# Constants, preparation and first attention in one program, by pairs of tiles, in an eight-core transformer kernel

**Trace summary.** How to read it: one execution, slowest core, us unless ns; L and a number is a source line. 1 busy time by engine, 2 the same in 40 slices (tenths; PEclk the granted TensorE clock), 3 DMA queues, 4 the chain that set the end, 5 groups by cost and what they waited for, 6 DMA issues and landing times. The chain is left out here.

```text
span 1003.6 us, 17418 instructions; the slowest of 8 cores (986.4 to 1003.6 us)
## 1 busy us (share of the span) xinstructions
PE 796.5 (79%) x6264; PEld 573.6 (57%) x6264; DVE 812.1 (81%) x1512; ACT 591.5 (59%) x1016; POOL 460.5 (46%) x314
## 2 busy tenths in 40 slices
PE   2878999999999999992465666655847696799995
PEld 0556888888888888871222232233426384455663
DVE  4949999999999999825999999992759765878885
ACT  2636777777777777521687888873835362334341
POOL 2608888888888888815899400001005102000000
PEclk9658999999999999855699999986988597999998
DMA  6800000100000000004222100000004100011101
GB/s 191 229 6 9 7 8 28 29 8 8 7 9 7 9 7 9 1 1 156 75 79 79 42 1 0 1 1 21 1 8 125 45 2 0 17 48 48 48 17 42
DMA packets 36927, 35.81 MB, mean 36 GB/s; under 512 B 12771, under 2 KB 33510, under 8 KB 36838
## 3 DMA queue, kind: packets, MB, share of 16 engines
q1 hardware_dynamic: 36646, 34.12, 11.4%
q0 software_dynamic: 192, 0.52, 0.2%
HBM read 24.15 MB, written 10.49 MB: 35 GB/s over the span
## 5 line engine op out<-in xcount | busy, mean ns | idle before, releaser
L467 POOL TENSOR_TENSOR attn_probs<-attn_probs,attn_fill 128x1024 f32<-128x1024 f32 x64 | 151.2, 2363 | 71.6 <-DVE attn_fill L653 71.6
L944 PE MATMUL psum<-w_gu,ffn_in_h 128*128 128x512 f16 x384 | 97.7, 394 | 63.1 <-ACT ffn_in_h L1028 46.0
L541 PE MATMUL psum<-values,attn_probs_t 128*128 128x34 f32 x1024 | 124.8, 279 | 0.6 <-DVE attn_heads_out L623 0.5
L541 PEld LDWEIGHTS psum<-values,attn_probs_t 128*128 128x128 f32 x1024 | 124.6, 199 | 1.2 <-issue 1.2
L471 POOL TENSOR_TENSOR attn_probs<-attn_probs,attn_row_max 128x1024 f32<-128x1024 f32 x64 | 122.0, 1906 | 0.9 <-DVE attn_row_max L665 0.9
L591 ACT ACTIVATE attn_probs<-attn_probs 128x1024 f32<-128x1024 f32 x64 | 67.7, 1058 | 74.9 <-POOL attn_probs L471 74.9
L1038 ACT ACTIVATE ffn_x<-psum 128x1536 f16<-128x1536 f32 x64 | 94.4, 1474 | 25.4 <-DVE ffn_in_fold L1168 21.7
L944 PEld LDWEIGHTS psum<-w_gu,ffn_in_h 128*128 128x128 f16 x384 | 33.8, 101 | 119.0 <-ACT ffn_in_h L1028 53.5
L1691 PE MATMUL psum<-res 128*128 128x512 f16 x408 | 96.3, 387 | 1.5 <-DVE wide L2012 1.5
L644 DVE TENSOR_TENSOR attn_probs<-psum,attn_mask 128x1024 f32<-128x1024 f32 x64 | 77.7, 1213 | 0.7 <-PE psum L521 0.6
L865 POOL TENSOR_SCALAR res<-res,rstd,shift 128x256 f32<-128x256 f32 x64 | 76.7, 1217 | 1.2 <-DVE shift L188 1.2
(11 more groups left out here) (309 smaller groups left out, 1751.5 us busy)
## 6 DMA issues: line engine op xcount, KB each, us to landing
res<-x SPq DMA_DIRECT2D x16, 512.0 KB, 10.2
h_spill<-res SPq DMA_DIRECT2D x32, 256.0 KB, 2.1
res<-expert_cols SPq DMA_DIRECT2D x17, 384.0 KB, 3.1
attn_mask<-mask SPq DMA_DIRECT2D x64, 32.0 KB, 1.8
prep_ctx_t<-ctx_T SPq DMA_DIRECT2D x1, 1024.0 KB, 6.4
x_spill<-res SPq DMA_DIRECT2D x2, 512.0 KB, 3.7
wide<-x_spill SPq DMA_DIRECT2D x2, 512.0 KB, 5.3
out<-wide SPq DMA_DIRECT2D x8, 128.0 KB, 1.8
```

The source lines that it names most:

```text
L467: nc.gpsimd.tensor_tensor(probs[:, slot], probs[:, slot], fill[:, :, :], ALU.add).then_inc(s["filled"], 1)
L541: last = nc.tensor.matmul(ps_v[:, 2 * pair:2 * pair + 2, :].rearrange("p h c -> p (h c)"), probs_t[:, slot, a], vbd[:, batch, pair], start ...
L944: last = nc.tensor.matmul(g.psum[:, 3 * j + b, :], h16[:, n % 2, k, j, :], w_gu[:, 0, k, S * b:S * (b + 1)], start=(k == 0), stop=(k == KC ...
```

**Old kernel.**

| | us |
|---|---|
| time, median of 3 runs | 1003.92 (995.53 to 1005.66) |
| profiled execution, its own time | 1005.39 |
| span of the profiled core | 1003.6 |
| PE busy | 796.5 (79%) |
| DVE busy | 812.1 (81%) |
| ACT busy | 591.5 (59%) |
| POOL busy | 460.5 (46%) |

**Task.**

```python
# first layer; the FFN, the second attention and the mixture of experts follow
h = layernorm(x)                                   # (16, 512, 256)
q = split_heads(h @ Wq + bq)                       # 16 heads of 16
k = split_heads(ctx @ Wk + bk)                     # ctx: (16, 64, 256)
v = split_heads(ctx @ Wv + bv)
score = einsum('bhqd,bhkd->bhqk', q, k) / sqrt(16)
score = score * mask                               # mask of 0.0 and 1.0
score = where(score == 0, -1e9, score)
out = einsum('bhqk,bhkd->bhqd', softmax(score), v)
x = x + (merge_heads(out) @ Wo + bo)
```

**Patch.**

`constants`, `attention_prep` and `attention` are taken out and `first_attention` does their work in one program, in rounds of two tiles. Context, Wk, Wv, Wq and Wo are split as each arrives. The statistics are taken and finished in three parts (tiles 0 to 3, 4 to 15, 16 to 63), the last over rounds 2 to 6, with an inverse square root by integer seed and three Newton steps on DVE in place of ScalarE's. The layer norm starts in round 0, the scores in round 4. Keys and values are made in rounds 0 to 3, and the second half of the keys is spread in rounds 7 and 9. Query products, the splits of h, q and o, and the residual take 2 tiles (256 or 512 columns) at a time. The output bias is no longer a product on PE: GpSimd adds it to the residual ahead of time, and DVE adds the projection from PSUM to it, in place of ACT's copy and GpSimd's add.

```diff
-LAGS = ((0, 1, 2, 3, 4, 5, 6, 7, 8, 9, 10, 11, 12), (0, 1, 1, 2, 3, 3, 4, 5, 6, 7, 8, 9, 10))
-def constants(nc, g):
-def attention_prep(nc, g, io, layer, kbd, vbd, wq, wo):
-def attention(nc, g, io, layer, res, kbd, vbd, wq, wo):
...
+def finish_tiles(nc, chain, g, tiles, done):
+    nc.vector.tensor_tensor(mean, even_m, odd_m, ALU.add)
...
+    chain(nc.vector.tensor_scalar(rstd.bitcast(I32), rstd.bitcast(I32), -1, ROOT_SEED, ALU.mult, ALU.add))
+    for n in range(3):
+        chain(nc.vector.tensor_tensor(shift, rstd, rstd, ALU.mult))
+        chain(nc.vector.scalar_tensor_tensor(shift, shift, -0.5, var, ALU.mult, ALU.mult))
+        chain(nc.vector.scalar_tensor_tensor(rstd, shift, 1.5, rstd, ALU.add, ALU.mult))
+    nc.vector.scalar_tensor_tensor(shift, mean, -1.0, rstd, ALU.mult, ALU.mult).then_inc(done, 1)
...
+def first_attention(nc, g, io, kbd, spare, wq, wo):
+    HT, QP, SC, PT, OT, OUT = 1, 2, 4, 5, 6, 7
+    PAIR = 2
+    N, COLS = NT // PAIR, PAIR * P
+    MASKS = 4
+    LOADS = (0, 1, 4, 8, 12, 16)
+    SPREAD_AT = (SC + 3, SC + 5)
+    HALF = B // 2
+    STATS = (slice(0, TPB), slice(TPB, 4 * TPB), slice(4 * TPB, NT))
+    BN_AT = {2: 9, 3: 9, 4: 10, 5: 10, 6: 10}
...
+            @block.gpsimd
+                for n in range(N + SC):
+                    if n in SPREAD_AT:
+                        spread(1, SPREAD_AT.index(n))
+                    if live(n, SC):
+                        u = n - SC
+                        for t in range(PAIR):
+                            v = probs[:, u % 2, t]
+                            pool.wait_ge(s["fill"], PAIR * u + t + 1)
+                            nc.gpsimd.tensor_tensor(v, v, fill[:, t], ALU.add).then_inc(s["filled"], 1)
+                        for t in range(PAIR):
+                            v = probs[:, u % 2, t]
+                            pool.wait_ge(s["max"], PAIR * u + t + 1)
+                            nc.gpsimd.tensor_tensor(v, v, bc(row_max[:, u % 2, t], 2, KEYS), ALU.subtract).then_inc(s["shifted"], 1)
+                        pool.wait_ge(s["normed"], u + 1)
+                        rows = g.res[:, PAIR * u:PAIR * (u + 1), :]
+                        nc.gpsimd.tensor_tensor(rows, rows, bc(bias[:, :], 1, PAIR), ALU.add).then_inc(s["biased"], 1)
...
+            @block.tensor
+                for n in range(N + OUT):
+                    if n == 1:
+                        pe.wait_ge(s["ctx_lo"], 2)
+                        keys(1, 0)
+                        keys(1, 1)
...
+                    if 2 <= n < SC:
+                        for b in range(HALF * (n - 2), HALF * (n - 1)):
+                            values(b)
+                    if live(n, SC):
...
+                        score(u, 0)
+                    if live(n, OUT):
...
+                        for t in range(PAIR):
+                            for k in range(KC):
+                                for i, (a, b) in enumerate(PASSES):
+                                    last = nc.tensor.matmul(ps_y[:, t], o_parts[:, u % 2, a, k, P * t:P * (t + 1)], wo[:, b, k],
+                                                            start=(k == 0 and i == 0), stop=(k == KC - 1 and i == 2))
...
+                    if live(n, PT):
+                        turn(n - PT, 0)
+                    if live(n, OT):
...
+                    if live(n, SC):
+                        score(n - SC, 1)
+                    if live(n, PT):
+                        turn(n - PT, 1)
+                        weigh(n - PT, 0)
+                    if live(n, HT):
...
+                    if live(n, QP):
...
-                                    last = nc.tensor.matmul(ps_q[:, m], wq[:, a, k, P * m:P * (m + 1)],
-                                                            h_parts[:, (j - QP) % 4, b, k],
+                                    last = nc.tensor.matmul(ps_q[:, m], wq[:, a, k, P * m:P * (m + 1)], h_parts[:, u % 2, b, k],
...
-                        nc.tensor.matmul(ps_y, g.ones_rows[:, :], g.bias_rows[:, 0], start=True, stop=False)
...
+                    if live(n, PT):
+                        weigh(n - PT, 1)
...
-                        nc.scalar.mul(y[:, slot], ps_y, 1.0 / WS).then_inc(s["y"], 1)
-                        nc.gpsimd.tensor_tensor(res[:, u, :], res[:, u, :], y[:, (j - RES) % 2], ALU.add).then_inc(s["residual"], 1)
...
+            @block.vector
+                for n in range(N + OUT):
...
+                    if n in BN_AT:
+                        for tile in range(measured, measured + BN_AT[n]):
+                            last = measure(tile)
+                        measured += BN_AT[n]
+                        if measured == NT:
+                            finish(2, last)
+                    if live(n, SC):
+                        mask_and_fill(n - SC, 0)
+                    if live(n, OUT):
...
+                        nc.vector.scalar_tensor_tensor(rows, ps_y[:, :, :], 1.0 / WS, rows, ALU.mult, ALU.add).then_inc(s["residual"], 1)
+                    if live(n, SC):
+                        mask_and_fill(n - SC, 1)
+                    if live(n, SC):
+                        largest(n - SC, 0)
+                    if live(n, PT):
+                        normalise(n - PT, 0)
+                    if live(n, OT):
...
+                        nc.vector.tensor_tensor(o_parts[:, u % 2, 1], ps_o[:, :, :], o_parts[:, u % 2, 0], ALU.subtract).then_inc(s["o_lo"], 1)
+                    if live(n, SC):
+                        largest(n - SC, 1)
...
+                            last = nc.vector.scalar_tensor_tensor(q_parts[:, u % 2, 1, m], ps_q[:, m], g.query_bias[:, m:m + 1],
+                                                                  q_parts[:, u % 2, 0, m], ALU.add, ALU.subtract)
...
+                    if live(n, PT):
+                        normalise(n - PT, 1)
...
+        first_attention(nc, g, io, spare.take(F16, 2, B, KC, HPG, KEYS), spare, wq, wo)
```

More of the change, by code:

```diff
@@ L47 @@
 EPS = 1e-5
+ABSENT = -1e9
 ROOT_SEED = 0x5f3759df
@@ new lines, in first_attention, with live, key_cols @@
+def first_attention(nc, g, io, kbd, spare, wq, wo):
+    HT, QP, SC, PT, OT, OUT = 1, 2, 4, 5, 6, 7
+    SCALE = 0.25 / WS
+    PAIR = 2
[6 more added lines that the diff above has]
+    BN_AT = {2: 9, 3: 9, 4: 10, 5: 10, 6: 10}
+    keys_of = kbd.rearrange("p a b m h k -> p a b m (h k)")
+    late = Region(spare.words[:, spare.at:])
+    ctx_t = spare.take(F32, KC, B * KEYS)
+    heads_out = late.take(F32, 2, PAIR, D)
+    o_parts = late.take(F16, 2, 2, KC, COLS)
+    w_raw = spare.take(F32, 4, KC, D)
+    fill = late.take(F32, PAIR, HEADS, KEYS)
+    ctx_parts = spare.take(F16, 2, KC, B * KEYS)
+    wkv = spare.take(F16, 2, 2, KC, D)
+    k_raw = spare.take(F32, 2, HALF * KEYS)
+    targets = [wkv[:, 0], wkv[:, 1], wq, wo]
+    with Stage(nc, "first") as st:
+        vbd = st.sb("vbd", [P, B, PAIRS, 2 * VC], F32)
+        k_parts = st.sb("k_parts", [P, 2, KC, B * KEYS], F16)
+        key_bias = st.sb("key_bias", [P, KC], F32)
+        value_bias = st.sb("value_bias", [1, D], F32)
+        bias = st.sb("bias", [P, D], F32)
+        parity = st.sb("parity", [P, 2], F32)
+        normed = st.sb("normed", [P, 2, PAIR, D], F32)
+        h_parts = st.sb("h_parts", [P, 2, 2, KC, COLS], F16)
+        q_parts = st.sb("q_parts", [P, 2, 2, KC, COLS], F16)
+        probs = st.sb("probs", [P, 2, PAIR, HEADS, KEYS], F32)
+        row_max = st.sb("row_max", [P, 2, PAIR, HEADS], F32)
+        probs_t = st.sb("probs_t", [P, PAIR, PAIRS, P], F32)
+        row_sum = st.sb("row_sum", [P, PAIR, HEADS], F32)
+        mask = st.sb("mask", [P, MASKS, PAIR, KEYS], F32)
+        ctx_loaded = [st.sem(f"ctx_loaded{c}") for c in range(2)]
+        w_loaded = [st.sem(f"w_loaded{n}") for n in range(4)]
+        x_loaded = [st.sem(f"x_loaded{n}") for n in range(len(LOADS) - 1)]
+        mask_loaded = [st.sem(f"mask_loaded{n}") for n in range(MASKS)]
+        loaded = {k: st.sem(f"loaded_{k}") for k in ("columns", "value_bias", "bias")}
+        s = {k: st.sem(k) for k in (
+            "tables", "head_tables", "cleared", "value_bias",
+            "ctx_hi", "ctx_lo", "w_hi", "w_lo", "k_product", "k_hi", "k_lo", "kbd_hi", "kbd_lo", "v_product", "v_stored",
+            "stat_steps", "stats", "normed", "biased", "h_t", "h_hi", "h_lo", "q", "q_hi", "q_lo", "scores", "masked", "fill",
+            "filled", "max", "shifted", "exp", "p_t", "p_t_out", "av", "recip", "heads", "o_t", "o_hi", "o_lo",
+            "projected", "residual", "stored")}
+        ps = g.psum
+        ps_h = ps[:, 0, :].rearrange("p (k n) -> p k n", k=KC)
+        ps_y = ps[:, 0, :].rearrange("p (t d) -> p t d", t=PAIR)
+        ps_s = ps[:, 1:3, :].rearrange("p a (h k) -> p (a h) k", k=KEYS)
+        ps_p = ps[:, 3:5, :].rearrange("p a (r q) -> p (a r) q", q=P)
+        ps_v = ps[:, 5, 0:PAIRS * 2 * VC].rearrange("p (h c) -> p h c", c=VC)
+        ps_o = ps[:, 6, :].rearrange("p (k n) -> p k n", k=KC)
+        ps_q = ps[:, 7, :].rearrange("p (k n) -> p k n", k=KC)
```

(171 more changed lines are left out.)

645 lines of the change are left out of this document (221 added, 424 removed).

**Effect.** Slower: a run takes 0.69% more time than it did.

Over 20 runs the changed kernel took 1007.25 us (median; 1004.85 us the lowest), the kernel before 1004.34 us in the same jobs. The ratio is 1.0069, 95% interval 1.0042 to 1.0096: slower by two thirds of a per cent, inside the 1% that was forecast as no change. (Ratios leave disturbed runs out; medians do not.) The profiled execution has a span of 1005.5 us; over its eight cores 996.6 to 1005.5 us, against 986.4 to 1003.6 us before. The kernel before falls into two groups: 8 of its 20 executions took 994 to 998 us, all but one of the others 1003.9 us or more. The changed kernel has no such fast group.

The account below looks back on a forecast made before the run. Two nearly level loops, PE and POOL with its fills, pace the first attention; POOL and fills stay at 11.0 us a pair. Terms -11.5 - 3 + 10 + 7 + 2 = +4.5, less about 3 for slack: 1005 us, range 984 to 1022.

Parts of the forecast that it names:

- The first mask multiply comes near 62 us instead of 73.5: Start of first attention: loads and statistics in parts, no 7.23 us square-root wait; counted as -11.5 us.
- Statistics and chain give 10 us back, the key spreads 7: First score rounds: 30 statistics and 16 small operations on DVE cost about 10 us; second key spreads on POOL 7 more.
- The drain is level, plus 2 us: End of the first attention: called level, yet entered in the sum as +2 us.
- About 3 us less for slack of DVE and ACT: Last term of the sum: about 3 us taken off +4.5 us for DVE and ACT slack.
- The steady rounds save 3 us: Steady first attention: POOL and fills need 11.0 us a pair against 11.1; about 3 us saved over 32 pairs.
- GpSimd's passes, with the fills that wait for them, as the pacer: Steady rounds: both 128x1024 passes, fills that cannot hide beside POOL, and a 1.2 us bias add make 11.0 us a pair.
- the residual: Steady rounds on DVE: adding the residual there was estimated at 0.6 us a pair.
- The 0.21 us a tile of the bias product on PE is kept only if PE is the pacer: Steady rounds: bias product leaves PE, an estimated 0.21 us; 13 us over 64 tiles if PE paces.
- the other case of the forecast, PE as the pacer and 985 us: First attention: PE paces, 13 us kept, run-in rounds absorb the statistics: 985 us; faster by over 1% had chance 0.29.

Follow-up runs that it names:

- the first four experiments: Single edits to the changed kernel: second key spreads early, 1001.15 us; third statistics early, 1006.45; GpSimd's bias add left out, 1006.16; VectorE's finished-row statistics left out, 1000.4.

**Why the prediction came out: right total, two sizes that cancelled.**

The forecast was 1005 us, no change, and 1007.25 us were measured. The total was right partly by luck: two steps missed by 10 us and more, in opposite directions. The main cause of the small loss is the run-in, the fourteen tiles behind the first mask multiply, which take 28.4 us longer. The change opens the score rounds early, and then puts 30 statistics, a chain of 19 small operations and half of the key spreads (two GpSimd passes of 4.1 us) into the first six of them, on DVE and GpSimd, which have nothing to spare. With both moved ahead of the first score the attention stage ended 12.0 us sooner and the kernel took 999.4 us, 0.9919 of the kernel before instead of 1.0069. With the key spreads alone moved, it took 1001.15 us, ratio 0.9999, and the loss was gone.

- *The first mask multiply comes near 62 us instead of 73.5.* It came at 61.95 us on the profiled core, at 63.05 in the median of the eight cores (72.85 before). Right.
- *Statistics and chain give 10 us back, the key spreads 7.* Mis-sized. From the mask multiply of tile 0 to that of tile 14 the median core took 100.8 us, against 72.4 before: 28.4 us more. Three things were missing. The two parts of the 10 us, 30 statistics of 0.34 us and 16 operations put at 0.28 each, make 14.7 by the prediction's own numbers, and it gives no reason for less; they measured 10.1 us and, for 19 operations, 4.1. (The row of the kernel before shows one such operation at 0.20 us, not 0.28.) The old pipeline went through its first fourteen tiles faster than through later ones: 72.4 us, where seven steady rounds of 11.2 are 78; that is six of the 28 us. The rest is what the added work does to the others: moving it all ahead shortened the stretch by 23.1 us, where the work itself is 18.9 (20 of the statistics, as ten stand ahead of tile 0, the chain and the two spreads). While DVE went through statistics, PE waited, its granted clock was 0.50 from 80 to 100 us on the profiled core, and then DVE waited for PE, whose set of 16 value products took 3.47 us there and 1.87 later, as PE's timeline of the changed kernel shows below. With the same statistics taken before the rounds opened, tile 14 came 5.5 us sooner although DVE had as much to do. GpSimd was short of time there too: with its bias add left out tile 14 came 7.2 us sooner. How much of the rest is the clock and how much the waits themselves stays open.
- *The drain is level, plus 2 us.* Wrong in size and sign. From the mask multiply of tile 62 to the end of the stage the median core took 41.8 us before and 28.6 after: 13.3 us less. The old drain handed on one tile a step, and ACT, PE and DVE took turns at each; the new one does two tiles a round. The granted clock does not explain it: the core of the kernel before with the best clock in its drain, 0.90, took 37.6 us, and the changed kernel's cores took 28.1 to 30.2 at 0.75 to 0.84. This step of the prediction had no row under it, and it hid the miss of the run-in: that the two cancel to within a few us is luck.
- *About 3 us less for slack of DVE and ACT.* No row stood under this term either, and no slack shows: the run-in took more than its parts, not less.
- *The steady rounds save 3 us.* They cost 1.6 us: 11.19 us a pair of tiles against 11.15 (two tiles of 5.57 us). The step that failed is GpSimd's passes, with the fills that wait for them, as the pacer. That loop is real, and was put at 11.0 us; it measured 10.93. But DVE's own list is 11.19 us, for the residual (0.60 us a pair, as estimated) and a fill that sits out a GpSimd pass (1.23 us in place of 0.69) came onto it. Leaving out GpSimd's bias add left the steady round at 11.19; leaving out 0.66 us of statistics on DVE brought 10.93; leaving out both brought 10.54.
- *The 0.21 us a tile of the bias product on PE is kept only if PE is the pacer.* It was not kept: PE has 1.9 of 50 us idle now, and the round is no shorter. So the other case of the forecast, PE as the pacer and 985 us, did not come. Whether PE, busy for all of 50 us before, paced the old rounds was not tested. The wider queries saved nothing on PE either. Before, 12 products of 128 columns take 0.67 us for one tile, start to start; now 12 of 256 take 1.33 us for two (PE before, then PE with bias add and statistics left out, where it never waits):

```profile
304.89 0.83 PE L493 MATMUL psum<-attn_h_parts,wq 128*128 128x128 f16 x12
305.56 0.28 PE L504 MATMUL psum<-ident,attn_heads_out 128*128 128x128 f32 x1
```

```profile
303.03 1.47 PE L474 MATMUL psum<-first_h_parts,wq 128*128 128x256 f16 x12
304.36 1.95 PE L398 MATMUL psum<-first_vbd,first_probs_t 128*128 128x34 f32 x16
```

The Trainium skill, "TensorE: Matmul & The Clock Gate", in the part on the clock gate, gives a start-to-start time of the columns at 2.4 GHz plus about 2.5 ns, measured as 55.6 ns for 128 columns. Both rows agree: 56 ns a product of 128 columns, and 111 ns for 256, where an estimate by the page's formula is 109.

The value products in the run-in and in the steady rounds (changed kernel, PE):

```profile
79.59 3.47 PE L401 MATMUL psum<-first_vbd,first_probs_t 128*128 128x34 f32 x16
...
303.65 1.87 PE L401 MATMUL psum<-first_vbd,first_probs_t 128*128 128x34 f32 x16
```

And the drain, on DVE. Before, one tile a step, with a wait for POOL's or PE's answer at each:

```profile
442.98 0.26 DVE L608 RECIPROCAL attn_row_sum<-psum 128x16 f32<-128x16 f32 x1 [3.80 <-PE psum L541]
...
456.45 0.43 DVE L628 TENSOR_TENSOR attn_o_parts<-psum,attn_o_parts 128x256 f16<-128x256 f32 x1 [3.17 <-ACT attn_o_parts L582]
...
462.29 0.43 DVE L661 BATCH_NORM_STATS2 stats<-res 128x6 f32<-128x256 f32 x1 [1.89 <-POOL res L463]
```

After, two tiles a round, and the residual added by DVE itself:

```profile
453.91 0.26 DVE L643 RECIPROCAL first_row_sum<-psum 128x16 f32<-128x16 f32 x1 [3.72 <-PE psum L401]
...
458.99 0.69 DVE L699 SCALAR_TENSOR_TENSOR res<-psum,res 128x512 f32<-128x512 f32 x1 [0.86 <-PE psum L437]
```

No run undid the drain alone; its 13.3 us are read from the two traces, and that the pairing of tiles brought them is argued and not shown.

**What to carry to other kernels.**

Starting a pipeline early pays only if the work that is still outstanding stays out of its rounds: here 9.8 us of earlier start were lost again, and more, while 30 statistics and 8 us of key spreads stood in the first rounds. With that work done ahead of the first round the first mask multiply came no earlier than in the kernel before (73.26 against 72.85 us), and the stage still ended 12.0 us sooner than with the whole change. Before work goes from one engine to another in a tight loop, write down each engine's round with the waits that cannot overlap: here DVE 11.19, GpSimd with its fills 10.93, and taking 1.28 us from the one that is not longest left the steady round as it was. And price the drain from rows as the rest is: it was 41.8 us here, and its 13.3 us were the largest gain of the change. With both moves made it was the only gain left against the kernel before.

**What the runs showed of the hardware.**

A VectorE operation with a pass of GpSimd beside it may take as long as the pass. A fill (fp32, SBUF to SBUF) takes 0.69 us alone, and ends 0.54 to 0.56 us after the GpSimd pass if one is running: 1.09, 1.23, 3.24 or 4.46 us by what was left of the pass. A split of weights with two inputs in SBUF took 4.53 us beside a key spread, 0.68 without. Statistics of rows (one SBUF input) beside the same kind of spread ran at their usual 0.335 us each, and so did the operations that read PSUM, which is why the spreads could be moved under them for nothing. The Trainium skill, "SBUF — State Buffer", section "Who interferes with whom", states this as a port pair that VectorE and GpSimd share and that one instruction holds to its end, for `tensor_scalar` in its fast mode (that the fill runs in it is inferred), and for an instruction with two SBUF inputs beside a GpSimd one that reads SBUF; the rows agree.

In the changed kernel the granted clock of TensorE was 0.50 from 80 to 100 us on the profiled core, in the run-in rounds in which it waited for DVE's statistics, and 0.66 again from 140 to 160 us, after it had waited behind the fill of 4.46 us. Before the change, two of eight cores had 0.57 in the drain from 425 to 450 us and ended the stage at 462.8 and 463.0 us, while the other six had 0.71 to 0.81 and ended at 448.3 to 454.9: eight us between cores that run the same program. Core 0, one of the two, and core 7, the first of the six to end (kernel before, columns as in rows 1):

```profile
425.00:450.00 25.00, 23.30 (x117) 20.39 (x116) 6.81 (x17) 7.38 (x14) 5.02 (x6) 0.57 0.00 1
425.00:450.00 25.00, 16.63 (x116) 12.25 (x116) 8.52 (x26) 8.44 (x17) 5.00 (x7) 0.81 0.02 3
```

The two are also the longest cores of the execution, 1003.6 and 1003.1 us, where the other six took 986.4 to 993.6. Since the slowest core is what is timed, this is a likely source of the two groups of the kernel before, near 995 and near 1004 us. It fits that in the jobs of the first four experiments its executions of 993 to 996 us have no core above 995 us, and those of 1003.7 to 1007.2 us have one to three cores above 1001 us, with mean clocks of 0.90 or less. Only one execution was traced, so it is not shown.
